# Gram of four samples as one whole-array matmul, and an earlier index load

**Trace summary.** How to read it: one execution, slowest core, us unless ns; L and a number is a source line. 1 busy time by engine, 2 the same in 40 slices (tenths; PEclk the granted TensorE clock), 3 DMA queues, 4 the chain that set the end, 5 groups by cost and what they waited for, 6 DMA issues and landing times.

```text
span 729.4 us, 14555 instructions
## 1 busy us (share of the span) xinstructions
PE 419.5 (58%) x6264; PEld 376.7 (52%) x6264; DVE 202.0 (28%) x219; ACT 243.7 (33%) x518; POOL 278.2 (38%) x297
## 2 busy tenths in 40 slices
PE   1645174462927639185481935729376392844887
PEld 1544062451917529184471935629265381844887
DVE  2455042160312504124040431404213061230213
ACT  1341061160603506044160531506133070420863
POOL 7617707235071441705326062350715417063000
PEclk9696575685867959577595875959668595675999
DMA  5452132021020210202111020210202102011000
GB/s 156 163 159 57 51 99 69 23 55 44 20 69 13 62 36 26 68 4 69 29 47 50 0 76 22 54 43 15 72 11 65 32 15 53 4 45 25 4 2 3
DMA packets 21271, 34.81 MB, mean 48 GB/s; under 512 B 8370, under 2 KB 10930, under 8 KB 21241
## 3 DMA queue, kind: packets, MB, share of 16 engines
q0 software_dynamic: 9216, 18.89, 10.3%
q1 hardware_dynamic: 11881, 15.46, 7.0%
q10 hardware_dynamic: 144, 0.01, 0.0%
HBM read 34.33 MB, written 0.01 MB: 47 GB/s over the span
## 4 chain that ended last, share of the span: by engine, by line
PE 49%; issue 38%; DMA 5%; ACT 5%; DVE 2%; SPq 1%; ACTq 0%; DVEq 0%
PE op L672 15%; PE gp L726 15%; PE wp L681 9%; DMA idx_hot<-in_ids_hot 5%; PE tp L696 4%; PE wp L767 2%; ACT pairs L507 2%; ACT embT L507 1%; PE wp L802 1%; SPq L264 1%; ACT hotT L507 1%; PE wp L672 1%; DVE pairs L390 0%; DVE hot L411 0%; DVE embT L440 0%
## 5 line engine op out<-in xcount | busy, mean ns | idle before, releaser
L350 POOL DMA_INDIRECT emb<-in_tbl,idx x288 | 277.2, 963 | 385.3 <-DMA idx<-in_ids 287.3
L726 PE MATMUL gp<-embT 128*32 128x27 f32 x4096 | 111.3, 209 | 261.2 <-issue 260.3
L726 PEld LDWEIGHTS gp<-embT 128*32 128x32 f32 x4096 | 81.1, 125 | 293.0 <-issue 290.5
L411 DVE TENSOR_TENSOR hot<-ip,row 125x2048 fp32r<-125x2048 f32 x56 | 127.8, 2289 | 244.3 <-PE op L672 186.2
L672 PE MATMUL op<-hot,tab_hi 125*128 125x256 f32 x480 | 138.9, 319 | 26.0 <-DVE tab_lo L422 14.0
L507 ACT ACTIVATE gram<-gp 128x432 f32<-128x432 f32 x32 | 30.2, 945 | 333.8 <-PE gp L726 333.8
L672 PE MATMUL op<-hot,tab_lo 125*128 125x256 f32 x480 | 133.4, 308 | 0.0
L672 PEld LDWEIGHTS op<-hot,tab_hi 125*128 125x128 f32 x480 | 105.3, 219 | 29.0 <-issue 25.3
L672 PEld LDWEIGHTS op<-hot,tab_lo 125*128 125x128 f32 x480 | 105.3, 219 | 0.7 <-issue 0.7
L507 ACT ACTIVATE embT<-tp 128x512 f32<-128x512 f32 (+1 forms) x80 | 87.0, 1192 | 0.7 <-PE tp L696 0.5
L475 DVE TENSOR_TENSOR pairs_lo<-wp,pairs_hi 117x512 fp32r<-117x512 f32 (+1 forms) x14 | 7.2, 552 | 146.4 <-ACT pairs_hi L507 146.4
(11 more groups left out here) (136 smaller groups left out, 442.1 us busy)
## 6 DMA issues: line engine op xcount, KB each, us to landing
idx_hot<-in_ids_hot SPq DMA_DIRECT2D x32, 256.0 KB
emb<-in_tbl,idx POOLq DMA_INDIRECT x288
emb<-in_dense SPq DMA_DIRECT2D x16, 64.0 KB
h<-in_tbl SPq DMA_DIRECT2D x2, 500.0 KB
gram<-in_tbl SPq DMA_DIRECT2D x2, 500.0 KB
embT<-in_tbl SPq DMA_DIRECT2D x2, 500.0 KB
emb<-in_tbl SPq DMA_DIRECT2D x2, 500.0 KB
h<-in_W_top SPq DMA_DIRECT2D x1, 512.0 KB
```

Source lines behind the costliest of these rows:

```text
L350: nc.gpsimd.indirect_dma_start(emb[t][:, f, :], None, tables[f - 1], bass.IndirectOffsetOnAxis(ap=idx[t][:, f - 1:f], axis=0),).then_inc(s ...
L411: nc.vector.tensor_tensor(hot[k % 2][:, :, :], indices.unsqueeze(1).broadcast_to([VP, VC, N]), row[0:VP, :].unsqueeze(2).broadcast_to([VP, ...
L726: last = nc.tensor.matmul(gp[b][32 * j:32 * j + 32, q * F:(q + 1) * F], embT[:, t, at:at + 32], embT[:, t, at:at + F], start=True, stop=True)
```

**Starting point.**

- time, median of 3 runs (range): 426.25 us (426.18 to 426.69)
- span of the profiled execution: 729.4 us
- busy: TensorE matmul, weight load: 419.5 us, 376.7 us
- busy: VectorE, ScalarE, GpSimd: 202.0 us, 243.7 us, 278.2 us
- mean granted clock of TensorE, share of full: 0.729
- chain that ended last: TensorE 49%, issue 38%, DMA 5%, ScalarE 5%, VectorE 2%

**Task.**

```python
e = stack([tbl_f[ids[:, f]] for f in range(26)], axis=1)            # 2048 x 26 x 128
combined = concatenate([dense[:, None, :], e], axis=1)              # 2048 x 27 x 128
interactions = einsum('bfd,bgd->bfg', combined, combined)
z = concatenate([dense, interactions[:, iu, ju]], axis=1)           # iu < ju
h = concatenate([z, dense], axis=1)                                 # 2048 x 607
h = maximum(h @ W_top1 + b_top1, 0)                                 # 512
h = maximum(h @ W_top2 + b_top2, 0)                                 # 256
y = h @ W_top3                                                      # 1
```

**Modification.** Each sample now has 32 columns in `embT` (27 vectors and 5 zero columns), and four samples lie side by side. One matmul takes these 128 columns as weights and moves the 4 x 27 real ones; only the four diagonal blocks of its result are kept. A step of 64 samples is 16 such matmuls in four parts of four, which alternate between the two `gp` banks. ScalarE copies quarters 0 and 1 of the partitions and VectorE quarters 2 and 3. The index buffer of a tile is loaded for the next batch once the gathers that read it have landed, where it waited for the tile's last transposes. Beside this, `embT`'s zero columns are written by VectorE in the first batch, `wd` shares the memory of `h1` and is loaded later, and in the last batch's list the first Gram step stands behind all "V" steps and "Z" behind the second Gram step's copies.

```diff
+    QG = 4
...
-    LAST = [("T", (0, 2)), ("V", 0), ("G", (0, 0)), ("V", 1), ("V", 2), ("C", (0, 0)), ("G", (0, 1)), ("Z", 0),
-            ("C", (0, 1)), ("T", (1, 0)), ("L1", 0), ("L1", 1), ("T", (1, 1)), ("D", 0), ("T", (1, 2)), ("L2", 0),
+    LAST = [("T", (0, 2)), ("V", 0), ("V", 1), ("V", 2), ("G", (0, 0)), ("C", (0, 0)), ("G", (0, 1)), ("C", (0, 1)),
+            ("Z", 0), ("T", (1, 0)), ("L1", 0), ("L1", 1), ("T", (1, 1)), ("D", 0), ("T", (1, 2)), ("L2", 0),
...
-        embT = sb_("embT", [P, TILES, P * F + 32 - F])
+        embT = sb_("embT", [P, TILES, P * 32])
...
-        wd = sb_("wd", [P, H1])
+        wd = h1[:, 0:2, :].rearrange("p m n -> p (m n)")
...
-        GU = TILES
+        GS = QB // QG
+        GU = TILES * 2 * GS // 2
...
+            def load_idx(u, t):
+                sp.dma_start(idx[t][:, :], ids[bass.ds(u * N + t * P, P), :]).then_inc(s_idx[t], 16)
+
             def load_tile(u, t):
                 at = u * N + t * P
-                sp.dma_start(idx[t][:, :], ids[bass.ds(at, P), :]).then_inc(s_idx[t], 16)
...
+                    sp.wait_ge(s_lo, NX + 3)
...
+            load_idx(0, 0)
             load_tile(0, 0)
+            load_idx(0, 1)
...
-                        n = (t + 1) * NG - 1
+                        for g, vectors in enumerate(GROUPS):
+
+                            rows = 16 * len([f for f in vectors if f])
+                            sp.wait_ge(s_emb[t][g], u * rows + rows)
+                        load_idx(u + 1, t)
+                    for t in range(TILES):
+
+                        n = t * NG
                         sp.wait_ge(tp_full[n % 2], u * TU + n // 2 + 1)
                         load_tile(u + 1, t)
...
-            nc.gpsimd.memset(embT[:, :, P * F:], 0.0).then_inc(s_pad, 1)
...
-            return embT[:, t, 0:P * F].rearrange("p (b f) -> p f b", f=F)[:, f:f + n, :]
+            return embT[:, t, :].rearrange("p (q j f) -> p f j q", j=J, f=32)[:, f:f + n, :, :]
...
+        def copy_gram(copy, t, b, s, quads):
+
+            at = t * Q + b * QB + s * QG
+            for j in quads:
+                lot = slice(32 * j, 32 * j + 32)
+                last = copy(gram[lot, :, at:at + QG].rearrange("p f r -> p r f"),
+                            gp[s % 2][lot, 0:QG * J * F].rearrange("p (k j f) -> p k j f", j=J, f=F)[:, :, j, :])
             return last
...
+                else:
+                    for t in range(TILES):
+                        nc.vector.memset(embT[:, t, :].rearrange("p (b f) -> p b f", f=32)[:, :, F:], 0.0)
...
-                    if step == "D":
+                    if step == "C":
+                        t, b = a
+                        for s in range(GS):
+                            dve.wait_ge(gp_full[s % 2], u * GU + (t * 2 + b) * GS // 2 + s // 2 + 1)
+                            copy_gram(nc.vector.tensor_copy, t, b, s, (2, 3)).then_inc(gp_free[s % 2], 1)
...
-                         tp[b][:, 0:len(vectors) * P].rearrange("p (f b) -> p f b", b=P)
+                         tp[b][:, 0:len(vectors) * P].rearrange("p (f j q) -> p f j q", j=J, q=Q)
...
-                        act.wait_ge(gp_full[b], u * GU + t + 1)
-                        at = t * Q + b * QB
-                        copy(gram[:, :, at:at + QB].rearrange("p f r -> p r f"),
-                             gp[b][:, 0:QB * F].rearrange("p (q f) -> p q f", f=F)).then_inc(gp_free[b], 1)
+                        for s in range(GS):
+                            act.wait_ge(gp_full[s % 2], u * GU + (t * 2 + b) * GS // 2 + s // 2 + 1)
+                            copy_gram(copy, t, b, s, (0, 1)).then_inc(gp_free[s % 2], 1)
...
-                        wait(pe, gp_free[b], u * GU + t)
-
-                        for q in range(QB):
-                            for j in range(J):
-                                at = (j * Q + b * QB + q) * F
-                                last = nc.tensor.matmul(gp[b][32 * j:32 * j + 32, q * F:(q + 1) * F],
-                                                        embT[:, t, at:at + 32], embT[:, t, at:at + F],
+                        for s in range(GS):
+                            n = (t * 2 + b) * GS // 2 + s // 2
+                            wait(pe, gp_free[s % 2], 2 * (u * GU + n))
+                            for k in range(QG):
+                                q = b * QB + s * QG + k
+                                four = embT[:, t, q * J * 32:(q + 1) * J * 32]
+                                last = nc.tensor.matmul(gp[s % 2][:, k * J * F:(k + 1) * J * F],
+                                                        four, four.rearrange("p (j f) -> p j f", f=32)[:, :, 0:F],
                                                         start=True, stop=True)
-                        last.then_inc(gp_full[b], 1)
+                            last.then_inc(gp_full[s % 2], 1)
```

More of the change, by code:

```diff
@@ L131, in dlrm_tower_kernel @@
                  h2[:, :, :].rearrange("p m n -> p (m n)")]
-        assert VC * D <= M1 * N <= F * R and NX * N + VC * D <= P * F and H1 <= M2 * N
+        assert VC * D <= M1 * N <= F * R and NX * N + VC * D <= P * 32 and H1 <= M2 * N
         first_hot = embT[:, 1, 0:NX * N].rearrange("p (x n) -> p x n", n=N)
@@ L158, in dlrm_tower_kernel @@
         s_zero = sem("s_zero")
-        s_pad = sem("s_pad")
         s_rowi = sem("s_rowi")
@@ L391, in copy_pairs @@
                             src[lot, i // 2 * P:(i // 2 + 1) * P].rearrange("p (j f) -> p j f", f=32)[:, :, f + 1:F])
+            return last
+        def copy_gram(copy, t, b, s, quads):
[4 more added lines that the diff above has]
+                            gp[s % 2][lot, 0:QG * J * F].rearrange("p (k j f) -> p k j f", j=J, f=F)[:, :, j, :])
             return last
@@ L438, in unit @@
                     dve.wait_ge(gp_full[1], u * GU)
+                else:
+                    for t in range(TILES):
+                        nc.vector.memset(embT[:, t, :].rearrange("p (b f) -> p b f", f=32)[:, :, F:], 0.0)
                 for t in range(TILES):
-                    nc.vector.tensor_copy(embT_of(NGV, NX, t), hotT[:, :, t * P:(t + 1) * P]).then_inc(hot_moved, 1)
+                    nc.vector.tensor_copy(embT_of(NGV, NX, t), hotT[:, :, t * P:(t + 1) * P].rearrange("p x (j q) -> p x j q", j=J)
+                                          ).then_inc(hot_moved, 1)
                 if not before(u, -1):
@@ L443, in unit @@
                 for step, a in steps(u):
-                    if step == "D":
+                    if step == "C":
[3 more added lines that the diff above has]
+                            copy_gram(nc.vector.tensor_copy, t, b, s, (2, 3)).then_inc(gp_free[s % 2], 1)
+                    elif step == "D":
                         if before(u, -1):
@@ L699, in _ @@
             pe.wait_ge(s_ident, 1)
-            pe.wait_ge(s_pad, 1)
             for k in range(NX):
@@ L745, in tower @@
                         for b in range(2):
-                            pe.wait_ge(gp_free[b], (u + 1) * GU)
+                            pe.wait_ge(gp_free[b], (u + 1) * 2 * GU)
                     for i in V_STEPS[a]:
@@ L821, in last_tower @@
                     pe.wait_ge(wp_free[b], (U - 1) * WU)
-                pe.wait_ge(gp_free[0], U * GU)
+                pe.wait_ge(gp_free[0], U * 2 * GU)
                 layer_1_dense(0)
                 layer_1_dense(2)
-                pe.wait_ge(gp_free[1], U * GU)
+                pe.wait_ge(gp_free[1], U * 2 * GU)
                 for i, vectors in enumerate(LAST_V):
```

**Effect.** New time over old: 1.252, so slower.

The changed kernel took 538.23 us (median of 4 runs, 530.63 to 538.86) against 426.47 us (426.18 to 427.0). The ratio of 1.252 and its interval, 1.241 to 1.263, count only the faster of the four runs, 530.63 and 537.75 us; the medians alone give 1.262. It is slower, as forecast, but by 112 us instead of 72. The profiled execution took 538.7 us for a span of 536.9 us, so this profile, unlike the one before, has the pace of the timed runs.

A forecast was written before the change was run, and what follows sets the result against it. The prediction took TensorE to bound the kernel: 426 us, plus 56 us for longer Gram matmuls and 16 us for emptying in parts, gave 498 us. The range was 462 to 530 us.

The forecast's parts named there:

- the one forecast to weigh most: Gram matmuls on TensorE: longer whole-array records were to add 56 us, the largest term.
- the longer matmul costs 56 us: Gram steps on TensorE: 3.0 us instead of 1.25, so 1.75 us more in each of 32 steps.
- 93 ns a record: Whole-array Gram matmul on TensorE: a transpose's 110 ns for 128 columns, scaled to 108; 32 records a step.
- the prediction's first step: Middle batch: TensorE sets the pace, the waits being nearly all its work, ScalarE copies it awaits, and issue stalls.
- 36 gathers at their busy time of 963 ns: GpSimd in each batch: 34.7 us of gathers, below a batch's roughly 45 us, so not in the chain.
- Its own rival: Gram steps on TensorE: issue stalls also occur unprofiled and fewer instructions remove them, about 415 us; faster given 0.08.
- the emptying in parts costs 16 us: Gram evacuation through two banks: part three waits for both copying engines, an estimated 0.5 us of stall a step.
- a small copy takes about 213 ns: ScalarE's Gram evacuation: one 945 ns copy becomes eight of about 213 ns, 0.76 us more a step.
- the earlier index load gives nothing: Index loads for GpSimd's gathers: freeing the gathers gains 0 us, since no gather stands in the chain.

**Why the prediction had the direction right and the size wrong.**

**The main cause of the 112 us is VectorE's queue, not the matmul.** The change empties each Gram step in four parts through two banks, and half of each part is copied by VectorE. At the third part TensorE needs the first part's bank back, but VectorE's next instruction is then, in most steps, a one-hot of 2.29 us that often waits for ScalarE's index copy itself, and the Gram copies are queued behind it. TensorE waits 60.7 us in all, 2.25 us on average in each of 27 of the 32 steps, and its granted clock is 0.911. With nothing changed but VectorE's order, Gram copies ahead of the one-hot, the kernel took 467.8 us instead of 538.2 and the granted clock was 0.974: 70 of the 112 us. The longer matmul is not needed for the loss: with the narrow matmuls of before put back into the changed kernel it took 545.2 us. So the direction came out right for another reason than the one forecast to weigh most. The Trainium skill, page "TensorE: Matmul & The Clock Gate", section "Architectural detail: the array is 16× 32×32, not 1× 128×128", calls VectorE's and ScalarE's queues "strict FIFO"; the traces agree, since both banks were full by 320.5 us and the copies started at 322.02 us, where the one-hot ended.

**Forecast: the longer matmul costs 56 us. Failed twice, in opposite senses.** The size of a step was too small: 93 ns a record, scaled by columns from a transpose, against 114 ns measured (3.65 us for 32 records instead of 3.0). The place was wrong by more: with the whole-array matmul alone the kernel took 440.1 us, 13.6 us more, because the prediction's first step, that TensorE sets the pace, does not hold. GpSimd does. Its gathers take 0.95 us and 0.30 us until the next begins; with the longer ones among them (288.9 us busy and 86.6 us between, over eight batches) that is 46.9 us a batch. With only a quarter of the Gram matmuls the kernel still took 425.5 us, ratio 0.998 (0.994 to 1.002), and TensorE waited 45.2 us for gathers. With the earlier index load alone, 425.4 us and the profile nearest to the kernel before, TensorE did no matmul in 424.3 - 342.4 = 81.9 us of the span; with the whole-array matmul alone in 438.3 - 391.0 = 47.3 us. Its busy time rose by 48.6 us, 34.6 of them went into this slack, and 14.0 showed.

**Why this was misread.** The profile before spans 729.4 us where the timed kernel needs 426. The prediction noticed this and struck out TensorE's "issue" stalls, but still took its picture of who waits for whom from that profile. In it GpSimd waits 287.3 us for indices, whose load waits for a tile's last transposes and so for the stalled TensorE, and no gather stands in the chain. And it counted 36 gathers at their busy time of 963 ns, 34.7 us, and left out the 0.30 us between two of them: the same trace lists 82.9 us of it, so that the count would have been (277.2 + 82.9) / 8 = 45.0 us, as long as the whole batch. Its own rival, that the issue stalls happen in timed runs too and the change removes them (about 415 us), finds no support: in the profile of 424.3 us the issue stalls ahead of the Gram matmuls are 10.6 us in all.

**Forecast: the emptying in parts costs 16 us. This is the term that failed most.** With the matmul alone at 440.1 us, the parts and the small pieces that came with them account for the other 98 us of 538.2, of which the order in VectorE's queue is 70. The mechanism was named, VectorE "just behind a lookup with a 2.29 us one-hot", but put at 0.5 us a step. Not counted was what comes before the one-hot: after a lookup ScalarE first moves the result and then copies the next indices, so that in the step shown in the trace after the one-hot began 1.1 us after the step did (318.59 to 319.70 us) and the copies 3.4 us after it (322.02 us). Also not counted was the clock: between the two orders of VectorE's list TensorE's busy time differs by 28.9 us for the same matmuls (428.0 us at a clock of 0.911, 399.1 us at 0.974).

**Forecast: a small copy takes about 213 ns. Failed.** It takes 345 ns. The 213 ns were the mean of a group labelled 64x104 that has 26 forms of 4 to 104 columns. The form of the label alone, in the trace before (busy us, mean ns):

```profile
L507 ACT ACTIVATE pairs<-wp 64x104 f32<-64x104 f32 x7 | 1.8, 262 | 0.9 <-PE wp L752 0.7
```

So the mix of forms explains 49 of the 132 ns that were missing; why a Gram copy of 108 columns takes 83 ns more still is not shown. Sixteen copies a step are 5.5 us of two engines where one copy had taken 0.945 us. With narrow matmuls and VectorE's copies moved ahead of the one-hot the parts still cost 23 to 33 us, and TensorE waited 35.0 us for ScalarE's Gram copies. How much of that is the copies' own length is not shown, since they stand in ScalarE's queue behind its other copies. The Trainium skill, page "TensorEngine Tiling (Array Packing)", section "PSUM Bottleneck", advises to read PSUM across several tiles of one bank at once; these numbers agree, as 432 columns in one copy of 128 partitions cost less than three of the small ones.

**Forecast: the earlier index load gives nothing. Right.** Alone it took 425.4 us, ratio 0.9995 (0.9969 to 1.0021). The reason given, that gathers are off the path, was wrong: they are the path, but their indices were there in time. With the old loads kept and only the Gram matmuls reduced, GpSimd waited 4.1 us for indices in the whole run.

**The last 42 us** (467.8 against 426.4) are 13.6 us of the whole-array matmul, measured alone, and 27.8 us of the parts and the small pieces on top of it (440.1 to 467.8 us). More than half of these 27.8 us is lost in the first batch, which took 59.8 us from its first Gram step to the next batch's, instead of 44.2: VectorE splits the weights there, the copies of two steps were not moved ahead of that, and TensorE still waited 3.0 and 5.2 us for them. Taken in the other order, parts first and then the longer matmul, the shares are 23 to 33 and 9 to 19 us.

What stays open: how the 27.8 us beyond these two waits divide between the length of the small copies, ScalarE's queue, and the pieces of the change that no run took apart (the layout of 32 columns, the memory of `wd`, the order of the last batch's list).

**What to carry to other kernels.**

Before a buffer is handed back in smaller parts, look at what the engine that empties it has next in its queue at that moment, and at what that instruction waits for: with two banks and four parts, a step can wait as long as the instructions ahead of the copies last, whatever its matmuls cost. And when a reordering is tried, look where it did not take hold, as in the first batch here. Add up each engine's busy time and the gaps between its instructions against the timed run, not against a stretched profile; here GpSimd's 45 us a batch were to be read there, and they decided what more TensorE work would cost. A mean over several forms is not the time of the form in its label (213 against 262 ns here).

**What the runs showed of the hardware.**

- In the kernel before, 128 fp32 Gram records of 27 columns took 1.25 us where they ran unstalled, 9.8 ns each; 32 records that move 108 columns through the whole array took 3.65 us, 114 ns each. A transpose of 128 columns, also one fp32 record, took 110 ns, so the time of a whole-array record did not scale with the columns moved (108 and 128).
- Indirect gathers of 128 rows start 1.25 us apart on GpSimd where nothing holds them up, 0.30 us of it between instructions.
- A copy of 32 partitions by 108 fp32 columns out of PSUM took 345 ns on VectorE and 346 ns on ScalarE; one of 128 partitions by 432 columns took 945 ns on ScalarE.
- The profile of the kernel before was 1.7 times as long as its timed runs, with "issue" stalls in the narrow Gram series; the kernel before with the earlier index load alone, which has the same series, was profiled in 424.3 us for 426.1 us.
